# A graph network on one core: the relation stage's tile products in threes, its rows five blocks earlier

## The diff under test

TensorE issues up to three tile products behind each edge block in place of two. VectorE takes a tile's rows 16 blocks behind its last edge block in place of 21, and the moments, the variance, the reciprocal deviation and the chunk's rows follow five blocks earlier too. Nothing else differs.

```diff
             for t in range(SUBS + 1 + HALVES * RELS):
                 if t < SUBS:
                     sub_products(t)
-                for _ in range(2):
+                for _ in range(3):
                     if tile < TILES and t >= last_sub(tile) + 4:
                         if i == 0:
                             tile_begin(tile)
...
-                    if back == 21:
+                    if back == 16:
                         tile_rows(tile)
-                    if back == 22:
+                    if back == 17:
                         tile_moments(tile)
                     if tile % CHUNK == CHUNK - 1:
                         c = tile // CHUNK
-                        if back == 23:
+                        if back == 18:
                             chunk_variance(steps, c)
-                        elif back == 25:
+                        elif back == 20:
                             one_over_sd(steps, 3, c)
-                        elif 26 <= back < 26 + CHUNK:
-                            chunk_row(c, back - 26)
+                        elif 21 <= back < 21 + CHUNK:
+                            chunk_row(c, back - 21)
             for tile in range(TILES):
-                if last_sub(tile) + 21 >= SUBS:
+                if last_sub(tile) + 16 >= SUBS:
                     tile_rows(tile)
-                if last_sub(tile) + 22 >= SUBS:
+                if last_sub(tile) + 17 >= SUBS:
                     tile_moments(tile)
```

## The computation

```python
def _L1_gnn_ref(h, norm, weight, gate_weight, src, dst, rel_type):
    all_msg = jnp.einsum('nf,rfo->rno', h, weight)
    msg = all_msg[rel_type, src] * norm
    all_gate = jnp.einsum('nf,rf->rn', h, gate_weight[..., 0])
    gate = jax.nn.sigmoid(all_gate[rel_type, src])[:, None]
    msg = msg * gate
    agg = jax.ops.segment_sum(msg, dst, num_segments=n_nodes)
    return jax.nn.relu(agg)
...
x = x + _L1_gnn_ref(_layernorm(x, axis=-1), edge_weight1, L1_gnn_weight, L1_gnn_gate_weight, src, dst, edge_type_16)
```

## The kernel as it stood

| | before |
|---|---|
| median of 3 runs | 2397.6 us (2396.34 to 2397.74) |
| the profiled execution | 2397.64 us, span 2395.8 us |
| TensorE busy in the span | 2181.6 us (91%) |
| VectorE / GpSimd / ScalarE busy | 1136.4 / 815.0 / 615.7 us |
| edge blocks' matmuls (L884) | 1664, 337.3 us busy |
| tile products' matmuls (L867) | 1600, 405.5 us busy |

### One profiled run, no edit

One profiled execution on the slowest core, in us unless ns is written; L12 is line 12 of the kernel. 1 busy time (PEld: TensorE's weight loads), 2 busy tenths in 40 slices (PEclk: granted clock), 3 DMA queues, 4 the chain that ended last, 5 costly groups with the idle time before them and its releaser, 6 DMA issues.

```text
span 2395.8 us, 31565 instructions
## 1 busy us (share of the span) xinstructions
PE 2181.6 (91%) x10782; PEld 1599.7 (67%) x10829; DVE 1136.4 (47%) x3054; ACT 615.7 (26%) x1129; POOL 815.0 (34%) x984
## 2 busy tenths in 40 slices
PE   4247999999999999999999999699999999997997
PEld 3213445465455546777777778589999999995776
DVE  6985877810000001234343433377767676762122
ACT  0055655611220000223333333301112121102131
POOL 1287888911113000000000000376666666650200
PEclk9998999999999999999999999799999999998999
DMA  4001122123313313000000001233333333311000
GB/s 111 0 1 56 56 81 71 42 77 113 107 42 109 96 56 113 1 1 12 1 12 12 1 25 45 70 111 96 97 96 97 96 97 96 96 52 36 11 22 21
DMA packets 110382, 139.84 MB, mean 58 GB/s; under 512 B 16255, under 2 KB 96072, under 8 KB 110104
## 3 DMA queue, kind: packets, MB, share of 16 engines
q1 hardware_dynamic: 86984, 79.72, 10.6%
q0 software_dynamic: 19968, 57.96, 8.8%
q10 hardware_dynamic: 3280, 0.21, 0.1%
HBM read 110.69 MB, written 27.16 MB: 58 GB/s over the span
## 4 chain that ended last, share of the span: by engine, by line
PE 82%; DVE 6%; issue 3%; POOL 3%; ACT 2%; DMA 2%; DVEq 1%; SPq 0%; PEld 0%; POOLq 0%; PEldq 0%
PE ps L665 22%; PE ps L867 14%; PE ps L884 11%; PE ps L797 7%; PE ps L814 7%; PE ps L837 6%; PE ps L973 4%; PE ps L959 3%; PE ps L687 3%; PE ps L644 2%; DVE hbs L1390 1%; POOL hau L503 1%; PE ps L646 1%; DVEq L1399 1%; DMA hau<-node_table,idx_src 1%
## 5 line engine op out<-in xcount | busy, mean ns | idle before, releaser
L561 POOL DMA_INDIRECT hau<-node_table,idx_src x416 | 396.9, 954 | 953.9 <-issue 851.1
L867 PE MATMUL ps<-hbs,hau 128*128 128x256 f32 x1600 | 405.5, 379 | 0.0
L884 PE MATMUL ps<-hau 128*128 128x192 f32 x1664 | 337.3, 329 | 23.3 <-DVE hau L1557 23.2
L884 PEld LDWEIGHTS ps<-hau 128*128 128x128 f32 x1664 | 292.7, 191 | 46.9 <-issue 18.3
L867 PEld LDWEIGHTS ps<-hbs,hau 128*128 128x128 f32 x1600 | 293.8, 190 | 22.3
L1586 DVE TENSOR_TENSOR hau<-ps,hau 128x384 f32 x416 | 230.9, 555 | 149.7 <-PE ps L884 136.9
L665 PE MATMUL ps<-slot,hau 128*128 128x512 bf16 (+2 forms) x1179 | 246.0, 353 | 3.9 <-DVE slot L1390 2.7
L1541 DVE SCALAR_TENSOR_TENSOR hbs<-ps,rout,hbs 128x256 f32<-128x256 f32 x200 | 88.8, 480 | 307.3 <-PE ps L797 307.3
L1094 ACT ACTIVATE hau<-zero_bf 128x4096 f32<-128x4096 bf16 x25 | 90.2, 3615 | 450.9 <-PE ps L867 450.9
L1128 ACT ACTIVATE slot<-ps,bn_t,bn_s 128x640 f32<-128x640 f32 x160 | 141.1, 884 | 251.5 <-PE ps L814 133.2
L503 POOL TENSOR_SCALAR hau<-iota_w,hau 128x128 bf16<-128x128 f32 x236 | 175.7, 751 | 82.1 <-PE ps L646 48.4
(11 more groups left out here) (273 smaller groups left out, 2657.2 us busy)
## 6 DMA issues: line engine op xcount, KB each, us to landing
slot<-counts SPq DMA_DIRECT2D x4, 3200.0 KB, 12.4
hbs<-counts SPq DMA_DIRECT2D x3, 3200.0 KB, 12.2
hau<-node_table,idx_src POOLq DMA_INDIRECT x416, 2.8
counts<-slot SPq DMA_DIRECT2D x2, 3200.0 KB, 11.5
counts<-hbs SPq DMA_DIRECT2D x2, 3200.0 KB, 11.3
hbs<-in_x SPq DMA_DIRECT2D x2, 3072.0 KB
counts<-slot SPq DMA_DIRECT2D x2, 2400.0 KB, 9.2
hbs<-counts SPq DMA_DIRECT2D x2, 2400.0 KB, 10.5
```

Source lines behind the costliest of these rows:

```text
L561: g.indirect_dma_start(out=ring[:, q % SLOTS, t % 4, :], out_offset=None, in_=node_table[:, :], in_offset=bass.IndirectOffsetOnAxis(ap=idx ...
L867: mm = pe.matmul(ps[:, 4 + tile % 2, 0:D], sums[:, h * RELS + r, p0:p0 + P], rw[h][:, r, :], start=(i == 0), stop=(i == HALVES * RELS - 1))
L884: mm = pe.matmul(ps[:, t % 4, h * MW:(h + 1) * MW], ring[:, q % SLOTS, t % 4, h * P:(h + 1) * P], spots[:, t % MBUF, :], start=True, stop= ...
```

## Timing with the edit

The edit hardly moved the run time (+0.3%).

The changed kernel takes 2404.97 us (median of 8 runs, 2403.19 to 2406.13) against 2397.67 us for the kernel before in the same comparison (2396.34 to 2399.77). The ratio is 1.003, with a 95% interval of 1.002 to 1.0039: slower by about 7.3 us.

The account below looks back on a forecast made before the run. The prediction took TensorE as the bound, with nothing to win back; about 9 us of stalls plus perhaps 2 us, some of it hidden, were taken as 9 us over no change (2397 us), giving 2406 us, range 2397 to 2415.

Parts of the forecast that it names:

- TensorE is the bound and has no idle time to win back; the end keeps its length: Stretch from 1700 to 2145 us: TensorE busy 445.00 of 445.00 us; 61 products left to drain in place of 62.
- A bare block takes TensorE 0.65 us and VectorE 0.90, and the rows between two sums make it 1.27: Blocks without products: two take TensorE 1.30 us; VectorE's sums follow at 0.90 us, or 1.27 with the tile's rows between.
- The stall comes at the seventh bare block, on its spot, 0.3 to 0.5 us: Seventh block from the first bare one: TensorE arrives at 3.9 us, spot made at about 4.2; 0.3 to 0.5 us stall.
- About 9 us in 23 tiles: Stalls at the seventh block, 0.3 to 0.5 us in each of 23 tiles: about 9 us.
- The fold and the variance may add 2 us: Fold of every third tile and variance of every fifth fall next to the stall and may add 2 us.
- Some of this can be hidden, so 9 us in all: Some loss can be hidden if weight loads slow the bare blocks anyway; 9 us taken against no change.
- The way to the other side: Four banks cover the six blocks without stall; time stays at 2397 us; chance of within 0.2% given as 0.28.

## Afterwards

### Why the prediction was right, and what in it was off

The main cause: VectorE takes each tile's rows right behind the second block of a run of six blocks without products behind them (bare blocks), and the rows make the spot of the seventh block (the matrix that VectorE prepares and that TensorE waits for) about 0.3 us too late for TensorE, which had not waited at all between 1576 and 2145 us before the change. In 22 tiles that is 6.9 us of waits, and the fold of every third tile, which stands behind the rows and the moments, adds to them. Between the first and the last product lie 7.7 us more (600.2 us before, 607.9 after), and the kernel is 7.3 us slower (2404.97 against 2397.67 us). With the rows put back 21 blocks behind and the products still in threes, the kernel took 2397.67 us, the time of before; with the rows and all that follows moved by a single block, to 17, it took 2398.78 us.

- *TensorE is the bound and has no idle time to win back; the end keeps its length.* Right. Products in threes alone, with the rows where they were, gave 2397.67 us, neither faster nor slower. From the last edge block's to the last product's matmul it takes 27.6 us in both kernels.
- *A bare block takes TensorE 0.65 us and VectorE 0.90, and the rows between two sums make it 1.27.* Right within the spread: 24 weight loads, six bare blocks, take 3.98 us, and the three sums of one bare run start 0.95, 1.84 and 3.07 us after the run's first matmul, where 0.95, 1.85 and 3.12 were forecast.
- *The stall comes at the seventh bare block, on its spot, 0.3 to 0.5 us.* The place is right: 24 weight loads go in one go, and the next wait for VectorE's spot line (L1557). The size is 0.26 to 0.39 us. That it came so near is partly luck. The forecast had the seventh spot ready at about 4.2 us, with a spot of 0.60 us as the trace before had it in one place; it takes 0.37 us and is ready at 4.03. It had TensorE ready at 3.9, and the weight load was ready at 3.76. The two errors nearly cancel. The weight load that the forecast added behind the spot costs little, as it starts 0.05 us after the spot's end.
- *About 9 us in 23 tiles.* This term was sized too high: the waits at the seventh block add up to 6.9 us, in 22 tiles. The last bare run has none.
- *The fold and the variance may add 2 us.* The fold alone does: 1.3 us of waits at the first product in seven tiles, and about 1.4 us at the block after it in five of them. The variance shows no loss of its own: the tile of the changed kernel from 1820.92 to 1846.08 us, which holds one, takes 25.16 us, as the tiles without a fold do.
- *Some of this can be hidden, so 9 us in all.* About 9.5 us of waits in the weight loads made the stage 7.7 us longer, so some 2 us were hidden. It was not by slower bare blocks, as the forecast had it, for six of them take 3.98 us, about the 0.65 us each of before; what hid the 2 us was not tried.
- *The way to the other side: the four blocks of lead cover six bare blocks just well enough.* Not with the rows among them, but with the rows left 21 blocks behind it is what was measured. With four products behind each block, and so nine bare blocks, the lead no longer covers the run even without the rows: 2420.47 us, with waits of some 0.25 us at each block from the seventh or eighth on; about 7 us of the 22.8 us lost belong to the normalised rows of a chunk of tiles, which then stand ahead of a spot in the bare run of four tiles.

The lead of the spots is not the only gate. With spots made five blocks ahead in place of four and the rows at 16, the kernel still took 2401.78 us: the fold in every third tile waits behind the rows and the moments, and in eight tiles the sum that frees a bank for the next block comes late, behind the rows and a load on VectorE's queue. So the remedy that the runs support is to keep the rows out of the bare run's first blocks, not to lengthen one queue. The Trainium skill, in "Perfetto Trace Analysis", section "Optimization Strategy", says that the same gap repeating on the engine that should be saturated can mean too few buffers for the next tile. The gap does repeat here, in 22 tiles, but no run added a buffer: a longer lead for the spots, in the eight buffers that were there, gave back 3.2 us, and a change of order alone 6.2.

### What to carry to other kernels

When a saturated engine gets filler work behind each step, bunching that filler leaves a stretch of steps without any, and there the engine that feeds it must keep up out of the lead it has built. Compare the length of the stretch times the difference in pace with that lead: here six blocks at 0.65 against 0.90 us just fitted a lead of four blocks, and nine did not. Side work of the feeding engine belongs where the filler is, or behind the last thing that the bare stretch waits for: one block later in the program order was worth 6 us here. And look at the weight loads' gaps, since matmul busy time can stay at 444.5 of 445 us while about 1.5% of the stretch is lost.

### What the runs showed of the hardware

VectorE's instructions overlap in the records: where four products stand behind a block, a sum, a value step and a spot of 0.55, 0.21 and 0.37 us follow each other in a period of 0.88 to 0.89 us (spots start at 1750.46, 1751.35 and 1752.23), less than their sum of 1.13. A pace that is read from starts is the one to calculate with. TensorE's weight load started 0.05 us after the end of the spot for which it waited (1825.17 and 1825.22 in the changed kernel).
